# Recurrence steps with the near product and decay first and the coefficient decay on GpSimd

**Profiler page.** The page is one execution under the profiler, slowest core; times in us unless marked ns, Lnnn a source line. Parts: engine busy times, 40 slices in busy tenths (PEclk is TensorE's granted clock), DMA queues, the critical chain, the costliest instruction groups (busy, mean ns, idle before and its releaser), DMA issues. The chain is left out here.

```text
span 547.2 us, 10207 instructions; the slowest of 8 cores (542.0 to 547.2 us)
## 1 busy us (share of the span) xinstructions
PE 458.0 (84%) x2459; PEld 354.7 (65%) x2459; DVE 405.5 (74%) x2014; ACT 384.6 (70%) x1392; POOL 136.9 (25%) x164
## 2 busy tenths in 40 slices
PE   5999999999999999874556878678688189898995
PEld 2787888888888888654335666567463146465894
DVE  1699888999898989654587878788777866262765
ACT  2699999999999999750566666666645538382762
POOL 0235334443433323341111011111103760000000
PEclk8899999999999999987657765777579669897899
DMA  8870000000000000052311122122000000000000
GB/s 163 219 238 1 1 1 2 1 2 0 2 0 2 0 2 1 1 176 83 116 41 54 47 86 88 44 87 84 2 2 0 0 1 1 0 2 1 0 2 10
DMA packets 9123, 21.42 MB, mean 39 GB/s; under 512 B 2508, under 2 KB 5384, under 8 KB 8296
## 3 DMA queue, kind: packets, MB, share of 16 engines
q1 hardware_dynamic: 8984, 20.25, 12.6%
q10 hardware_dynamic: 80, 0.52, 0.4%
HBM read 19.79 MB, written 0.19 MB: 37 GB/s over the span
## 5 line engine op out<-in xcount | busy, mean ns | idle before, releaser
L394 ACT ACTIVATE a_P<-a_E,a_least 128x128 f32<-128x128 f32 x256 | 99.9, 395 | 0.0
L241 POOL TENSOR_TENSOR a_P<-a_P,a_rl 128x512 f32<-128x512 f32 x64 | 66.6, 1040 | 122.2 <-DVE a_rl L485 122.2
L492 DVE CUSTOM_DVE_ANT_0 a_E<-a_sp,causal 128x128 f32<-128x128 f32 x256 | 57.9, 281 | 0.5 <-PE a_sp L146 0.5
L927 ACT ACTIVATE rec_YC<-rec_PN 128x32 f32<-128x32 f32 x128 | 29.8, 233 | 38.9 <-DVE rec_PN L1001 27.7
L444 DVE TENSOR_TENSOR a_ZL<-a_zp,a_ZH 128x512 fp32r<-128x512 f32 x57 | 39.4, 692 | 18.3 <-ACT a_ZH L380 16.4
L394 ACT ACTIVATION_READ_ACCUMULATOR a_P<-a_E,a_least 128x1 f32 x256 | 49.0, 191 | 0.0
L511 DVE TENSOR_TENSOR a_PTL<-a_tp,a_PTH 128x512 fp32r<-128x512 f32 x64 | 43.5, 680 | 3.2 <-ACT a_PTH L420 3.0
L523 DVE TENSOR_TENSOR a_OL<-a_op,a_OH 128x512 fp32r<-128x512 f32 x64 | 43.5, 680 | 1.0 <-ACT a_OH L426 1.0
L426 ACT CAST a_OH<-a_op 128x512 fp32r<-128x512 f32 x64 | 37.8, 590 | 6.0 <-PE a_op L146 3.1
L329 PE MATMUL a_tp<-ident,a_P 128*128 128x128 f32 x256 | 38.5, 272 | 0.7 <-POOL a_P L241 0.7
L420 ACT CAST a_PTH<-a_tp 128x512 fp32r<-128x512 f32 x64 | 37.8, 591 | 0.3 <-PE a_tp L329 0.3
(11 more groups left out here) (331 smaller groups left out, 1351.0 us busy)
## 6 DMA issues: line engine op xcount, KB each, us to landing
rec_GW<-gstore SPq DMA_DIRECT2D x15, 512.0 KB, 4.3
DWT<-in_dwT SPq DMA_DIRECT2D x1, 1664.0 KB, 9.1
GP<-in_gpT SPq DMA_DIRECT2D x1, 1664.0 KB, 10.6
UP<-in_upT SPq DMA_DIRECT2D x1, 1664.0 KB, 14.1
CTXT<-in_ctxT SPq DMA_DIRECT2D x1, 1024.0 KB, 7.4
XT<-in_xT SPq DMA_DIRECT2D x1, 768.0 KB, 10.1
rec_UT<-rec_uTk SPq DMA_DIRECT2D x12, 64.0 KB
CTXT<-in_wk ACTq DMA_DIRECT2D x1, 512.0 KB, 6.0
```

The costliest lines, as they stand in the source:

```text
L241: nc.gpsimd.tensor_tensor(Pb[:, n % 3], Pb[:, n % 3], rl[:, n % 2, :].unsqueeze(2).to_broadcast([P, HU, S]), ALU.mult).then_inc(pn_ready, 1)
L394: ins = nc.scalar.activation(Pb[:, n % 3, h, :], Eb[:, n % 2, h, :], ACT.Exp, scale=-1.0, bias=least[:, n % 2, h:h + 1], accum_out=total[: ...
L492: ins = nc.vector.tensor_tensor_reduce(Eb[:, n % 2, h, :], sp[n % 2][:, h, :], nmask[:], 1.0, MOST, ALU.add, ALU.min, accum_out=least[:, n ...
```

**Old kernel.**

| | us |
|---|---|
| time, median of 3 (lowest to highest) | 549.72 (549.67 to 549.86) |
| the profiled execution's own time | 548.99 |
| span of its slowest core, the profiled one | 547.2 |
| busy: PE, DVE, ACT, POOL | 458.0, 405.5, 384.6, 136.9 |
| scans of the recurrence on DVE (L1001), 112 of them | 31.3 busy, 2.2 idle before |
| sigmoids on ACT (L927), 128 of them | 29.8 busy, 38.9 idle before |
| coefficient decays on DVE (L993, all widths), 128 of them | 29.0 busy, 7.3 idle before |
| POOL idle before `U` (L772) | 103.4 |

**Task.**

```python
def step(W, x_t):
    pre = jnp.einsum('boi,bi->bo', W, x_t)
    y_t = jax.nn.sigmoid(pre)
    dW = jnp.einsum('bo,bi->boi', y_t, x_t) - (y_t ** 2)[..., None] * W
    W_new = W + lr * dW            # lr = 1/128
    return (W_new, y_t)
```

**Patch.** Each step makes the product and the decay of the row two ahead before the product of the rest, and makes the decay of the rest after the doubled add. The coefficient decay of steps 0 to 5 is made on GpSimd in two operations. Row 2 of a block comes from the first near product (now 48 columns), and the add for the rows 3 to 7 is made inside step 0.

```diff
@@ GpSimd, in slot(k, j), after mask(0) of block 0 @@
+                        for s in range(C - 2):
+                            kept = coefs(j, slice(0, s + 1)) if s else coefs(1 - j, slice(0, 1))
+
+                            pool.wait_ge(sq_ready, C * k + s + 1)
+                            nc.gpsimd.tensor_scalar(beta[:, s % 2], sq[:, s % 2], -1.0, 1.0, ALU.mult, ALU.add).then_inc(beta_ready, 1)
+                            need(pool, cy_ready, C * k + s)
+                            need(pool, fin_ready, C * k + s)
+                            pool.wait_ge(beta_ready, (C - 2) * k + s + 1)
+                            nc.gpsimd.tensor_tensor(coefs(j, slice(0, s + 1)), beta[:, s % 2].unsqueeze(1).to_broadcast([P, s + 1, B]),
+                                                    kept, ALU.mult).then_inc(fin_ready, 1)
@@ TensorE @@
-                            nc.tensor.matmul(np0, cTk[:, 1 - j, :], gm[1 - j][:, 0, 0:2 * B], start=True, stop=True).then_inc(near_ready, 1)
-                            nc.tensor.matmul(np_rest, cTk[:, 1 - j, :], gm[1 - j][:, 0, 2 * B:], start=True, stop=True).then_inc(near_ready, 1)
+                            nc.tensor.matmul(np0, cTk[:, 1 - j, :], gm[1 - j][:, 0, 0:3 * B], start=True, stop=True).then_inc(near_ready, 1)
+                            nc.tensor.matmul(np_rest, cTk[:, 1 - j, :], gm[1 - j][:, 0, 3 * B:], start=True, stop=True).then_inc(near_ready, 1)
@@ VectorE, start of a block (k > 0) @@
                             nc.vector.tensor_tensor(both(1), twice(np0[:, 1:2, :]), twice(t0[:, 1:2, :]), ALU.add).then_inc(pr_ready, 1)
-
-                            dve.wait_ge(near_ready, 2 * k)
-                            nc.vector.tensor_tensor(rest(2), np_rest, t0[:, 2:C, :], ALU.add).then_inc(rest_ready, 1)
+                            nc.vector.tensor_tensor(row(2), np0[:, 2:3, :], t0[:, 2:3, :], ALU.add).then_inc(third_ready, 1)
@@ VectorE, step s @@
-                                nc.vector.tensor_tensor(products[:, 0:n], pairs, y.unsqueeze(1).to_broadcast([P, n, B]),
-                                                        ALU.mult).then_inc(gt_ready, 1)
+                                nc.vector.tensor_tensor(products[:, 0:1], pairs[:, 0:1], y.unsqueeze(1), ALU.mult).then_inc(near_gt_ready, 1)
 
                             dve.wait_ge(sq_ready, pair + 1)
                             if n > 0:
-                                dve.wait_ge(rest_ready, RESTS * k + s + 1)
+                                if s == 0:
+                                    dve.wait_ge(third_ready, k + 1)
+                                else:
+                                    dve.wait_ge(rest_ready, RESTS * k + s + 1)
                                 decay(row(s + 2), row(s + 2), 1).then_inc(q_ready, 1)
                                 if n > 1:
-                                    decay(rest(s + 3), rest(s + 3), n - 1).then_inc(qr_ready, 1)
+                                    nc.vector.tensor_tensor(products[:, 1:n], pairs[:, 1:n], y.unsqueeze(1).to_broadcast([P, n - 1, B]),
+                                                            ALU.mult).then_inc(gt_ready, 1)
+                                if s == 0 and k:
+
+                                    dve.wait_ge(near_ready, 2 * k)
+                                    nc.vector.tensor_tensor(rest(3), np_rest, t0[:, 3:C, :], ALU.add).then_inc(rest_ready, 1)
 
                                 dve.wait_ge(q_ready, (C - 2) * k + s + 1)
-                                dve.wait_ge(gt_ready, (C - 2) * k + s + 1)
+                                dve.wait_ge(near_gt_ready, (C - 2) * k + s + 1)
                                 nc.vector.tensor_tensor(both(s + 2), twice(row(s + 2)), twice(products[:, 0:1]),
                                                         ALU.add).then_inc(pr_ready, 1)
                                 if n > 1:
+                                    if s == 0:
+                                        dve.wait_ge(rest_ready, RESTS * k + 1)
+                                    decay(rest(s + 3), rest(s + 3), n - 1).then_inc(qr_ready, 1)
+                                if n > 1:
+                                    dve.wait_ge(gt_ready, (C - 3) * k + s + 1)
                                     dve.wait_ge(qr_ready, (C - 3) * k + s + 1)
                                     nc.vector.tensor_tensor(rest(s + 3), rest(s + 3), products[:, 1:n], ALU.add).then_inc(rest_ready, 1)
 
-                            need(dve, cy_ready, pair)
-                            if s:
+                            if s >= C - 2:
+                                dve.wait_ge(cy_ready, pair)
                                 dve.wait_ge(fin_ready, pair)
                                 decay(coefs(j, slice(0, s + 1)), coefs(j, slice(0, s + 1)), s + 1).then_inc(fin_ready, 1)
-                            else:
-                                decay(coefs(j, slice(0, 1)), coefs(1 - j, slice(0, 1)), 1).then_inc(fin_ready, 1)
```

More of the change, by code:

```diff
@@ L540, in recurrence @@
              p_ready, pr_ready, y_ready, yt_ready, sq_ready, gt_ready, q_ready, qr_ready, rest_ready, cy_ready, fin_ready, ra_ready,
-             zero_ready, next_ready,
+             zero_ready, next_ready, third_ready,
              c_loaded) = [s_(w) for w in (
@@ L545, in recurrence @@
                  "p_ready pr_ready y_ready yt_ready sq_ready gt_ready q_ready qr_ready rest_ready cy_ready fin_ready ra_ready "
-                 "zero_ready next_ready "
+                 "zero_ready next_ready third_ready "
                  "c_loaded").split()]
@@ L732, in recurrence @@
                 sq = lsb("sq", [P, 2, B])
+                beta = lsb("beta", [P, 2, B])
+                beta_ready, near_gt_ready = s_("beta_ready"), s_("near_gt_ready")
                 gt = lsb("gt", [P, 2, C - 2, B])
@@ L736, in recurrence @@
                 rp = lps("rp", [P, B, 2 * C])
-                ctp0 = lps("ctp0", [P, D + 2 * B])
-                ctp, np0 = ctp0[:, 0:D], ctp0[:, D:D + 2 * B].rearrange("p (t b) -> p t b", b=B)
+                ctp0 = lps("ctp0", [P, D + 3 * B])
+                ctp, np0 = ctp0[:, 0:D], ctp0[:, D:D + 3 * B].rearrange("p (t b) -> p t b", b=B)
                 np1, utp = lps("np1", [P, D]), lps("utp", [P, D])
-                np_rest = np1[:, 0:(C - 2) * B].rearrange("p (t b) -> p t b", b=B)
+                np_rest = np1[:, 0:(C - 3) * B].rearrange("p (t b) -> p t b", b=B)
                 gp = [lps("gp0", [P, 3, CB]), lps("gp1", [P, 4, CB])]
@@ L784, in window @@
                         if k > GRING:
-                            sp.wait_ge(gt_ready, (C - 2) * (k - GRING + 1))
+                            sp.wait_ge(near_gt_ready, (C - 2) * (k - GRING + 1))
                             sp.wait_ge(next_ready, k - GRING + 1)
@@ L963, in slot @@
                             nc.vector.tensor_tensor(both(1), twice(high[:, 1:2, :]), twice(low[:, 1:2, :]), ALU.add).then_inc(pr_ready, 1)
-                            nc.vector.tensor_tensor(rest(2), high[:, 2:C, :], low[:, 2:C, :], ALU.add).then_inc(rest_ready, 1)
+                            nc.vector.tensor_tensor(row(2), high[:, 2:3, :], low[:, 2:3, :], ALU.add).then_inc(third_ready, 1)
+                            nc.vector.tensor_tensor(rest(3), high[:, 3:C, :], low[:, 3:C, :], ALU.add).then_inc(rest_ready, 1)
                         else:
```

**Forecast.** The prediction took VectorE to bound the recurrence's steps: some 0.78 us freed a block against the split, waits and moved add, net 0.34 us more, over 15 to 16 blocks 5 us, so 554.6 us, range 550.5 to 559.5.

**Outcome.** Change in run time: +3.4%.

The change makes the kernel slower: 567.89 us, median of 4 runs, beside 549.69 us of the kernel before on the same chip. The ratio is 1.0335, with a 95% interval of 1.0318 to 1.0353, so 18 us are added. That is outside the range of the prediction. One of the four runs was a slow one (580.37 us, with one die at a lower granted clock); the ratio is of the other three.

What follows compares the result with a forecast made beforehand.

Steps and rivals of the forecast that it cites:

- VectorE bounds the steps, and the uncovered wait outweighs what GpSimd takes over: In the recurrence, VectorE bounds each block's steps; added costs exceed the freed slots by net 0.34 us a block; slower 0.80.
- The size of a wait: At the large add: a reader starts 0.04 us after its predecessor's end; decay to add about 0.45 us, 0.11 more.
- Step 5 (the last one with an add) as 0.05 us shorter: In the recurrence's step 5, the step sum was to become 0.05 us shorter.
- Step 0 as 0.19 us longer for the moved add: In step 0, the 80-column first add behind the scan brings its own wait: first row to second scan 0.19 us more.
- The split product as 0.05 us a step: In five steps, an added instruction costs about 0.08 us, of which the shorter large product gives back some 0.03.
- The freed 0.78 us of issue slots: In steps 0 to 5, moving coefficient decays to GpSimd frees VectorE slots of 0.09 to 0.20 us, some 0.78 a block.
- Its rival, 542 us by counting the slots in full: In the recurrence, waits hide behind other issue work; 0.78 less 0.3 counts fully, 16 times: about 542 us; faster 0.14.
- GpSimd keeps up, so it costs nothing: On GpSimd, two small operations fit in a 0.9 us step; the last decay's wait falls in slack before the last square.
- a late handover: Opposite risk in the recurrence: GpSimd's handover takes longer than a step, for 560 us and more; no chance of its own.

**Why the prediction had the direction right and the size wrong.**

The main cause of the 18 us is the new order of VectorE's instructions, together with the split product and the late first add that belong to it: it lengthens steps 0 to 4 of every block. Its largest part is the uncovered wait in front of the large add (the add to the rows from the third ahead on), which now stands right behind the decay that it reads. From the start of a row's own decay to the start of this add, products and first add left out, the five steps that have one took 1.68 us a block before and take 2.48 us in the changed kernel (blocks 1 to 15, eight cores), and 1.59 us again with that decay put ahead, the add's two waits exchanged and the first add back. With the new order alone, and the coefficient decays left on VectorE, the kernel took 574.06 us beside 548.83, 25 us more. With the coefficient decays on GpSimd alone it took 549.48 us, no difference.

- **VectorE bounds the steps, and the uncovered wait outweighs what GpSimd takes over.** This was the predicted reason for a slower kernel, and it held. With the decay of the rest moved back ahead of the doubled add (the add of the row two ahead, which the next scan reads), one instruction moved, the kernel took 560.59 us instead of 567.89; the recurrence has 5.2 us of that.
- **The size of a wait: the step that failed.** The prediction took 0.04 us from an instruction's end to the start of its reader, from the doubled add in the kernel before. The large add starts 0.10 us after the end of its decay. The doubled add has the wait that holds it first and a fulfilled one behind; the large add has them the other way round. With only these two waits exchanged the gap fell to 0.03 us, a block from 9.94 to 9.62 us, and the time to 560.31 us. The prediction had 0.34 us a block for everything; this term alone is another 0.3 (0.06 us or a little more in five steps).
- **Step 5 (the last one with an add) as 0.05 us shorter.** It is 0.03 us longer (0.81 instead of 0.78). Its scan now waits for the doubled add, and starts 0.10 us after its end, not 0.04.
- **Step 0 as 0.19 us longer for the moved add.** The first row to the second scan is 0.27 us longer (1.99 instead of 1.72, block 0 included). With the first add moved back to the start of the block it is 0.15 us shorter; most of the rest is the wait above. Yet that kernel took 568.41 us, as its steps 1 to 5 got 0.30 us longer beside GpSimd's work.
- **The split product as 0.05 us a step.** It costs more. From a product's start to the start of the next instruction the six steps of a block took 0.91 us before, and 1.30 us with the new order alone (blocks 1 to 15, eight cores): 0.07 us in each of steps 0 to 3 and 0.11 us in step 4, where a part is the doubled add's own wait for its decay. That is 0.39 us a block and not 0.25.
- **The freed 0.78 us of issue slots** (a slot is the time from an instruction's start to the start of the next one). With the new order alone a block takes 10.44 us, and 9.94 in the changed kernel: moving the coefficient decays gives 0.50 us, as the slot in step 5 filled a wait, and so the last 0.2 was not to be had. In the old order it gives only 0.18 us a block (9.02 to 8.84; 0.24 without block 0), since there the decay filled the scan's wait for the doubled add in every step. The prediction took the 0.10 us from the 32-column decay's start to the scan's start as what the decay holds the scan back; with the decays on GpSimd alone that step got 0.06 us shorter. Its rival, 542 us by counting the slots in full, fails on this.
- **GpSimd keeps up, so it costs nothing.** Behind block 0 it keeps up: in five of the six steps it stood idle in every block, waiting for the next square. In block 0 it does not: its masking comes first and delays the first coefficient decay, ScalarE's square of step 2 waits for that decay, and VectorE waits 0.88 us for the square, which adds 1 us once. And where GpSimd keeps up it still has a cost: VectorE's product of 16 columns takes 271 ns in the changed kernel and 178 with the coefficient work off GpSimd, that of 32 columns 239 and 208. Summed over a block's products, large and small, this is 0.24 us of duration on the slowest core, and 0.23 us in the mean from each product's start to the next instruction (1.52 and 1.30); of the 0.58 us of slots that could be had 0.50 came, so about 0.1 to 0.2 us of it was felt. The prediction priced only a late handover. With three edits together (the decay ahead, the large add's waits exchanged, the first add back) the kernel took 556.79 us, still 7 us more than before. No run takes that rest apart, but its trace shows both parts: from each product's start to the next instruction a block takes 1.62 us, 0.39 more than before for the split and another 0.32 beside GpSimd, against what the moved decays free. The stage behind the recurrence has 1.5 us of the 7.
- **No term for anything outside the recurrence.** From the last scan to the end the median core takes 146.95 us instead of 144.1. TensorE's granted clock was 0.63 and 0.58 in two stretches of 12 us of this stage where it had been 0.96 and 0.86. Cores of the kernel before show 142.9 to 145.5 us there, those of the changed one 144.2 to 147.3. With the new order alone the median is 144.5, with the coefficient decays on GpSimd alone 146.9. What sets the clock's level there was not tried. It is 2.8 us of the 18, and nearly the same amount took back most of the 3.1 us that the coefficient decays on GpSimd alone had gained in the recurrence.

Added up for a block: 0.34 predicted, 0.30 for the larger wait in five steps, 0.08 for step 5 (0.03 longer, not 0.05 shorter), 0.14 for the split, 0.1 to 0.2 beside GpSimd and 0.06 for block 0's delay, spread over the blocks, make 1.0 to 1.1, where 0.92 was measured. So the terms cover each other in part: in step 4, for one, a held product hides the doubled add's wait for its decay. The measured 0.92 us times 16 blocks and the 2.8 us of the stage behind give 17.5 of the 18 us.

**What to carry to other kernels.**

When an in-order engine is the bound, count a step by its waits as well as its issue slots. An instruction that seems to hold the next one back may only fill a wait that is there anyway, and then moving it to an idle engine gives little: here 0.18 us of 0.78. Keep something independent between a write and its reader, and where two waits stand in front of an instruction, try the one that will hold it first. Check the first block by itself, as its order of work on a helping engine can differ. Read the gap for the pair of instructions and waits at hand, not from another pair.

**What the runs showed of the hardware.**

**The order of two waits.** The same add behind the same decay starts 0.10 us after its end with the holding wait last, and 0.03 us with it first. The doubled add, with its holding wait first, also shows 0.03 us. The scan behind the doubled add also has its holding wait last and also shows 0.10 us; exchanging its waits was not tried. The Trainium skill, page "VectorE: DVE Perf Modes", section "The DRAIN you can't avoid", says of eight chained copies that "the semaphore costs nothing extra here". In these traces independent instructions of 16 columns start 0.07 us apart (306.37 and 306.44 in the changed kernel), and the one that waits for its predecessor 0.20 us behind it (311.17 and 311.37), so here the measurement differs.

**GpSimd holds some of VectorE's instructions.** In the changed kernel (eight cores), products of 32 columns that overlap a coefficient product of GpSimd take 261 ns in the mean, the others 204. The doubled adds take 189 and 194 ns, the 16-column decays 172 and 170, the scans 280 and 287: only the products are held. The Trainium skill, page "SBUF — State Buffer", section "Who interferes with whom", says that a VectorE instruction with two SBUF inputs contends with a GpSimd instruction that reads SBUF. For the products the trace agrees; the adds, decays and scans have two SBUF inputs as well, and show nothing. What tells them apart stays open.

**What counts is which of the two starts first, not that they overlap.** In the changed kernel 283 products of 16 columns start before GpSimd's coefficient product and run into it: they take 160 ns, as long as with GpSimd idle. Another 218 start within it, 0.03 us or more after its start, and take 253 ns in the mean. The products of 32 columns that take 261 ns all start within it, and end 0.07 us after GpSimd's end. With the coefficient decays moved to GpSimd and VectorE's order left alone, 371 of the 405 products that overlap start first, which fits with that kernel hardly showing the cost.

**A shift in time between the two engines moves this cost.** With the first add put back at the start of the block, the small product of steps 2 to 5 started within GpSimd's in 409 of 480 cases instead of 102, and took 276 ns in the mean instead of 175, and a saving of 0.15 us a block became a loss of 0.18 (9.94 to 10.12).
